# Loading each batch of x in two halves, the first half as the first transfer of the kernel

**Profiler page.** The page is one execution under the profiler, slowest core; times in us unless marked ns, Lnnn a source line. Parts: engine busy times, 40 slices in busy tenths (PEclk is TensorE's granted clock), DMA queues, the critical chain, the costliest instruction groups (busy, mean ns, idle before and its releaser), DMA issues. The chain is left out here.

```text
span 1777.6 us, 32120 instructions
## 1 busy us (share of the span) xinstructions
PE 1698.9 (96%) x11280; PEld 1389.1 (78%) x11280; DVE 1241.2 (70%) x2864; ACT 985.3 (55%) x2320; POOL 561.3 (32%) x489
## 2 busy tenths in 40 slices
PE   5689999999999999999999999999699999999998
PEld 4567777777777777778777777777489999999998
DVE  6778878887887788878788787876555454554543
ACT  6556666666666666666666666665424333333332
POOL 4444334433344344434443344333201100110100
PEclk9899999999999999999999999999899999999999
DMA  8300000002000002000001100001200000000000
GB/s 279 114 13 7 7 7 13 7 8 95 13 7 7 7 7 102 7 7 7 13 7 59 43 13 7 7 1 37 90 1 25 25 1 24 25 1 25 13 13 13
DMA packets 35805, 51.45 MB, mean 29 GB/s; under 512 B 2305, under 2 KB 26881, under 8 KB 35649
## 3 DMA queue, kind: packets, MB, share of 16 engines
q1 hardware_dynamic: 35648, 49.39, 8.4%
HBM read 35.23 MB, written 14.16 MB: 28 GB/s over the span
## 5 line engine op out<-in xcount | busy, mean ns | idle before, releaser
L1187 ACT ACTIVATE probs<-aps,nmax 128x1024 f32<-128x1024 f32 (+7 forms) x512 | 378.9, 744 | 226.0 <-DVE nmax L1235 220.7
L1235 DVE CUSTOM_DVE_ANT_0 aps<-aps,mask_row 128x1024 f32<-128x1024 f32 (+7 forms) x512 | 388.7, 769 | 143.6 <-PE aps L43 138.2
L1119 PE MATMUL aps<-ident,probs 128*128 128x128 f32 x2304 | 329.5, 273 | 0.6 <-ACT pT L1198 0.6
L43 PE MATMUL aps<-kTh,qh 128*128 128x512 f32 (+3 forms) x768 | 294.3, 383 | 14.1 <-POOL ql L1330 7.7
L1119 PEld LDWEIGHTS aps<-ident,probs 128*128 128x128 f32 x2304 | 272.1, 140 | 22.9 <-issue 1.6
L1198 ACT COPY pT<-aps 128x512 f32<-128x512 f32 (+3 forms) x483 | 233.1, 506 | 90.3 <-PE aps L1119 87.7
L43 PE MATMUL aps<-pT,v 128*64 128x512 f32 (+3 forms) x1536 | 268.9, 492 | 0.8 <-ACT pT L1198 0.8
L43 PE MATMUL aps<-kTl,qh 128*128 128x512 f32 (+3 forms) x768 | 258.3, 344 | 0.0
L43 PE MATMUL aps<-kTh,ql 128*128 128x512 f32 (+3 forms) x768 | 223.9, 346 | 0.0
L1323 POOL TENSOR_TENSOR rot<-rot 64x512 f32<-64x512 f32 x128 | 164.4, 1285 | 186.4 <-DVE rot L1249 186.4
L43 PEld LDWEIGHTS aps<-pT,v 128*64 128x64 f32 x1536 | 101.5, 137 | 152.9 <-issue 142.7
(11 more groups left out here) (177 smaller groups left out, 3043.5 us busy)
## 6 DMA issues: line engine op xcount, KB each, us to landing
wqs<-wq_scratch SPq DMA_DIRECT2D x30, 256.0 KB, 2.7
raw_numbers<-in_x SPq DMA_DIRECT2D x4, 1024.0 KB, 7.2
acc<-in_x SPq DMA_DIRECT2D x8, 512.0 KB, 3.6
x_scratch<-acc SPq DMA_DIRECT2D x8, 512.0 KB, 2.9
x<-x_scratch SPq DMA_DIRECT2D x8, 512.0 KB, 3.9
out<-x SPq DMA_DIRECT2D x7, 512.0 KB, 2.9
heads<-in_heads SPq DMA_DIRECT2D x4, 640.0 KB, 9.8
wout<-in_Wout SPq DMA_DIRECT2D x4, 512.0 KB, 9.7
```

Of the source, the lines that this page charges most:

```text
L43: return nc.tensor.matmul(out, lhsT, rhs, start=start, stop=stop, skip_group_check=True)
L1119: last = nc.tensor.transpose(tps[:, TS.index(x) % 3, j * P:(j + 1) * P], probs[c][:, c * (pair % 2), a, off:off + P], t.ident[:])
L1187: nc.scalar.activation(probs[c][:, c * (r % 2), a, off:off + w], sps[:, at:at + w], ACT.Exp, bias=nmax[:, c, a, j:j + 1], scale=-1.0, accu ...
L1235: nc.vector.tensor_tensor_reduce(out=s, in0=s, in1=mask[:, N - PW[c][j]:N], scale=-1.0, scalar=3.0e38, op0=ALU.add, op1=ALU.min, accum_out ...
```

**Timings so far.**

| | before |
|---|---|
| time, median of 3 runs | 1778.98 us (1778.82 to 1780.37) |
| profiled execution: its time, its span | 1779.4 us, 1777.6 us |
| TensorE matmul busy | 1698.9 us (96%) |
| VectorE, ScalarE, GpSimd busy | 1241.2 (70%), 985.3 (55%), 561.3 us (32%) |
| mean granted TensorE clock | 0.988 |
| moved by transfers | 51.45 MB, mean 29 GB/s |

**Task.**

```python
def _layernorm(x, axis=-1, eps=1e-05):
    m = jnp.mean(x, axis=axis, keepdims=True)
    v = jnp.var(x, axis=axis, keepdims=True)
    return (x - m) / jnp.sqrt(v + eps)

# attention, on the normalized x
q = x @ Wqa @ Wqb
ckv = x @ Wkva
compressed, k_pe = (ckv[..., :KV_RANK], ckv[..., KV_RANK:])
kv = compressed @ Wkvb
...
q_pe = _rope(q_pe)
k_pe = _rope(k_pe)
...
scores = jnp.einsum('bhnd,bhmd->bhnm', qf, kf) * scale
scores = jnp.where(causal, scores, jnp.finfo(scores.dtype).min)
attn = jax.nn.softmax(scores, axis=-1)
out = jnp.einsum('bhnm,bhmd->bhnd', attn, v)
...
# the layer
x = x + _L0_attn_ref(_layernorm(x, axis=-1), ...)
x = x + _L0_ffn_ref(_layernorm(x, axis=-1), ...)
```

**Change tried.** The x of every batch is loaded by two transfers of 512 KB, each with its own semaphore, instead of one of 1024 KB. The first half of batch 2 is the first transfer of all, ahead of the identity; the second half comes behind the input weights. The halves of batches 0 and 1 each wait for the two transposes of the same group g of the batch whose buffer they take, where the whole load waited for the last of its four. The statistics of a group wait for their own half.

```diff
-        x_loaded = [sem("x_even_loaded"), sem("x_odd_loaded")]
+        x_loaded = [[sem(f"x_{name}_half_{g}_loaded") for g in range(2)] for name in ("even", "odd")]
...
-            def load_x(b):
-                if turn(b) >= 2:
-                    last = max((x for x in TENSOR if x[:2] == TX(before(b, 2), 0, 0)[:2]), key=lambda x: COUNT[x])
-                    sp.wait_ge(*done(last))
-                sp.dma_start(xb[b % 2], x_v[b]).then_inc(x_loaded[b % 2], 16)
+            def load_x(b, halves=(0, 1)):
+                for g in halves:
+                    if turn(b) >= 2:
+                        for k in range(KC):
+                            sp.wait_ge(*done(TX(before(b, 2), k, g)))
+                    tiles = slice(4 * g, 4 * g + 4)
+                    sp.dma_start(xb[b % 2][:, tiles, :], x_v[b][:, tiles, :]).then_inc(x_loaded[b % 2][g], 16)
...
+            load_x(2, (0,))
             sp.dma_start(t.ident[:], ins["ident"]).then_inc(ident_loaded, 16)
-            load_x(2)
             load_in()
+            load_x(2, (1,))
             load_x(3)
...
-                dve.wait_ge(x_loaded[b % 2], 16 * (turn(b) // 2 + 1))
+                dve.wait_ge(x_loaded[b % 2][g], 16 * (turn(b) // 2 + 1))
```

**Forecast.** TensorE bounds the whole span, 96% busy, but the start is bound by the chain from VectorE's 6.17 us wait for batch 2's x. The one gain, 1778.98 - 2.8, gives 1776.2 us, range 1773.9 to 1778.9.

**Effect.** New time over old: 0.9983, so close to no change.

With the change the kernel took 1776.26 us (median of 17 runs, 1774.39 to 1778.73) against 1779.0 us before (17 runs, 1777.53 to 1781.71). The ratio is 0.9983, 95% interval 0.9977 to 0.999. The profiled execution has a span of 1775.7 us at a mean granted clock of 0.987.

What follows compares the result with a forecast made beforehand.

Steps and rivals of the forecast that it cites:

- The arrival of the first half: Kernel start: batch 2's first 512 KB, issued at 0.72 and taking 3.6 us, lands at about 4.3, 2.8 us sooner.
- From arrival to the first normalization: Kernel start: from x's arrival to ScalarE's first normalization takes 4.13 us, so that should start at 8.4.
- The weights and the second half: Kernel start: input weights, with 832 KB not 1344 KB, copied by 6.5 us; second half lands near 7 and hides.
- The later loads: Later batches: loads were not waited for; asking for batch 0's first half some 7 us sooner saves nothing.
- two more issues on SyncE: SyncE: two more transfer issues at 0.4 us each fall in its idle time.
- The carry to attention: First block: no waits for transfers from 20 to 60 us, so attention, at 73.2, begins 2.8 us sooner.
- The carry to the end: Kernel end: the 2.8 us gained at the start carries through in full, from 1778.98 to 1776.2 us.
- one danger: At 80 to 90 us: granted clock 0.65 recovers 10 us later, 3.5 us less full-speed work, leaving 1779.7 us.

**Why the prediction was right, and which of its steps were off.**

The main cause of the gain is that batch 2's first four tiles reach the core 2.75 us sooner (VectorE's first statistics at 4.33 instead of 7.08 us), and that everything up to the start of attention hangs on them. With batch 2 alone loaded in halves, and all other batches as before, the kernel took 1776.36 us, a ratio of 0.9983 (0.9975 to 0.9992), the same as the full change; with the later batches alone in halves it took 1778.5, ratio 0.9998 (0.9989 to 1.0006), against 1779.0 before.

- **The arrival of the first half.** The forecast took the 3.6 us that other 512 KB loads of x took to land, and gave 4.3; the trace has 4.33. Most of it is the size: splitting the load without moving it ahead of the identity brought the statistics to 4.83, moving it ahead without splitting only to 6.57.
- **From arrival to the first normalization.** Forecast at 4.13 us, as before, so at 8.4; it took 3.82, and began at 8.15. This term was mis-sized. Before, GpSimd's first small operation took 0.58 us, beside VectorE's subtraction that makes the low part of the weights; with the statistics ahead of the weights it took 0.23. In all three traces in which the two overlapped it took 0.58, in the other five 0.23. Beside VectorE's statistics, which read one input, the same operation kept its 0.23 us (at 11.30 in the kernel before), so it is not any work of VectorE that holds it up. The Trainium skill, "SBUF — State Buffer", section "SBUF: two separate sides", states that GpSimd and a VectorE operation with two inputs in SBUF hold a shared pair of ports by turns, whole instructions long. The trace agrees: GpSimd's operation ended at 9.57, 0.09 us behind VectorE's subtraction, which reads two. No run moved the subtraction alone.
- **The weights and the second half.** Forecast were a copy of the weights done by 6.5 us and a second half there near 7, from the KB ahead of and in each landing: 832 KB for the weights, 1344 KB before. The copy was done at 7.33 and the second half there at 8.37. The sum of KB leaves out what is issued behind: the weights landed at about 6.7 us, and by then some 1.4 MB had moved (267, 347, 266, 253 and 338 GB/s in the five microseconds from 2 to 7), so transfers issued behind them ran beside them. The second half took 6.1 us from its issue at 2.23. Both hid, as forecast: ScalarE still waited 0.82 us for GpSimd, and VectorE's 0.31 us wait for the second half was over before its result was wanted. With the weights behind both halves normalization began at 8.64, 0.49 us later, while the first half itself arrived 0.50 us later; the place of the weights cost next to nothing.
- **The later loads.** Said to be worth nothing, and no gain from them can be seen. With batch 0 asked for anywhere between 12.3 and 20.1 us, attention began 49.95 to 50.01 us behind the eleventh matmul of the first projection in all eight traces. The forecast counted two more issues on SyncE; there are four, of no effect.
- **The carry to attention.** Forecast 2.8 us; 2.83 in the traced pair. That the figures agree so closely is luck, since two misses cancel: 3.07 us at the first transpose, less 0.25 us because the step from 0.43 to 0.23 us between TensorE's matmuls fell later in the sequence. In eight traces the eleventh matmul came 3.02 to 4.31 us behind the first, and two traces of the changed kernel gave 3.80 and 4.31. The forecast had no such term.
- **The carry to the end.** Forecast in full, 1776.2; the median is 1776.26. The forecast named one danger, that TensorE's granted clock recovers at another point of the work. It is real but has no fixed sign. In one traced pair the changed kernel began the experts' full matmuls 2.7 us sooner and ended 1.9 us sooner: behind the same pause of TensorE it had a granted clock of 0.66 instead of 1.00 from 1280 to 1290 us, and the kernel before lost part of that again later. A second trace of the changed kernel began attention 0.75 us later than the first and ended 2.5 us sooner; it was level at 119 us, after a clock of 0.86 instead of 0.80 from 70 to 120 us, and most of its lead arose after 1176 us. Over 17 runs of each kernel the medians differ by 2.7 us, and the interval of the ratio, 1.8 to 4.1 us, holds the 2.8.

**What to carry to other kernels.**

When a kernel opens with a wait for its first input, load first only as much of it as the first engine's first group reads, with a semaphore of its own: here half the bytes brought 2.6 us and the place in the queue 0.5 us, both measured at TensorE's first transpose; in the medians of the time the 0.5 us cannot be seen. The later loads, for which nothing on the chain waited, gained nothing that could be measured from being split or asked for sooner; look for the wait before splitting. For a change of a few microseconds compare landmarks of the traces near the change (first transpose, start of the next stage), and take the end from many runs, since single executions of one kernel differ by as much as the gain.

**What the runs showed of the hardware that I had not expected.**

- TensorE's pace at its first work steps up at another point in each execution. The 128x512 matmuls started 0.43 us apart, which is 512 columns at 1.2 GHz, then 0.23 us apart, near its 2.4 GHz level, in a stretch where the profile shows the granted clock as 1.00 throughout; the clock is not to be read from that column at the start of this kernel. The weight loads between them fell from 0.33 to 0.19 us at the same point, so not the matmuls alone were slower. At the start of the experts' matmuls the column does show it (0.50 up to 1272 us). The Trainium skill, "TensorE: Matmul & The Clock Gate", section "What's actually happening", states that the window in which activity is looked at is "free-running" and does not restart with the kernel, so that the transition varies between runs. The two traces of one kernel agree: 3.80 and 4.31 us for the same eleven starts.
- The transfers of the first microseconds overlap in time. The second half of x was issued fourth and landed 6.1 us later, where a 512 KB load in the attention stage took a median of 3.5 us; from 6 to 8 us the core's transfers moved 338 and 385 GB/s.
